# Packing the third part of the experts' gate and up products

## The diff under test

The third part's products are divided otherwise. The gate weights' tile now holds 352 gate columns and 32 up columns behind them, so that the third gate product has 128 columns: 96 of gate and the first 32 of up. The other 64 up columns are multiplied in two halves of 250 rows, the first into partitions 0 to 63 of the up bank and the second into partitions 64 to 127. VectorE gathers the third part of `hidden` with five instructions where there was one: 32 partitions of 500 elements, and four of 32 partitions and 250 elements. An expert's gate and up weights come by four DMAs where there were two.

```diff
+GATE_UP_LOADS = 4
+
 def load_expert_gate_up(sp, ins, m, e, s):
-    load_gate_up(sp, m.expert_w[s], ins["w_gate"][bass.ds(e, 1), :, :].rearrange("o d f -> (o d) f"),
-                 ins["w_up"][bass.ds(e, 1), :, :].rearrange("o d f -> (o d) f"), m.gate_up_loaded[s])
+    wg, wu, _ = m.expert_w[s]
+    gate = ins["w_gate"][bass.ds(e, 1), :, :].rearrange("o (k p) f -> p (o k) f", p=128)
+    up = ins["w_up"][bass.ds(e, 1), :, :].rearrange("o (k p) f -> p (o k) f", p=128)
+    for dst, src in ((wg[:, :, 0:F], gate), (wu[:, :, 0:256], up[:, :, 0:256]),
+                     (wg[:, :, F:F + 32], up[:, :, 256:288]), (wu[:, :, 256:F - 32], up[:, :, 288:F])):
+        sp.dma_start(dst, src).then_inc(m.gate_up_loaded[s], 16)
...
         def gate_up(e, s, use, f):
             if f == 0:
-                pe.wait_ge(m.gate_up_loaded[s], use * 32 + 32)
+                pe.wait_ge(m.gate_up_loaded[s], use * (16 * GATE_UP_LOADS) + 16 * GATE_UP_LOADS)
...
             for wt, bank in ((w[s][0], gp[q]), (w[s][1], up[q])):
                 for k in range(KH):
-                    last = nc.tensor.matmul(bank[0:FN[f], 0:CAP], wt[:, k, 128 * f:128 * f + FN[f]],
-                                            xT[s][:, k, :], start=k == 0, stop=k == KH - 1)
+                    if f < NF - 1 or wt is w[s][0]:
+                        last = nc.tensor.matmul(bank[:, 0:CAP], wt[:, k, 128 * f:128 * f + 128],
+                                                xT[s][:, k, :], start=k == 0, stop=k == KH - 1)
+                        continue
+                    for c in range(2):
+                        last = nc.tensor.matmul(bank[64 * c:64 * c + 64, 0:CAP // 2],
+                                                wt[:, k, 256:320],
+                                                xT[s][:, k, CAP // 2 * c:CAP // 2 * (c + 1)],
+                                                start=k == 0, stop=k == KH - 1)
             last.then_inc(gu_done, 1)
...
         def hidden(e, s, f):
...
-            nc.vector.tensor_tensor(hid[s][0:FN[f], f, :], sg[q][0:FN[f], :], up[q][0:FN[f], 0:CAP],
-                                    ALU.mult).then_inc(hid_done, 1)
+            if f < NF - 1:
+                nc.vector.tensor_tensor(hid[s][:, f, :], sg[q][:, :], up[q][:, 0:CAP],
+                                        ALU.mult).then_inc(hid_done, 1)
+                return
+            nc.vector.tensor_tensor(hid[s][0:32, f, :], sg[q][0:32, :], gp[q][96:128, 0:CAP], ALU.mult)
+            for c in range(2):
+                cols = slice(CAP // 2 * c, CAP // 2 * (c + 1))
+                for r in range(2):
+                    rows = slice(32 + 32 * r, 64 + 32 * r)
+                    last = nc.vector.tensor_tensor(hid[s][rows, f, cols], sg[q][rows, cols],
+                                                   up[q][64 * c + 32 * r:64 * c + 32 * r + 32, 0:CAP // 2],
+                                                   ALU.mult)
+            last.then_inc(hid_done, 1)
...
-        m.expert_w = [mlp_weights(nc, ctx, f"expert{s}") for s in range(2)]
+        m.expert_w = [(sb(f"expert{s}_gate", [128, KH, F + 32]), sb(f"expert{s}_up", [128, KH, F - 32]),
+                       sb(f"expert{s}_down", [128, len(FN), D])) for s in range(2)]
```

## The computation

```python
def _mlp(h, wg, wu, wd):
    return jax.nn.silu(h @ wg) * (h @ wu) @ wd
...
E = 16                                              # experts; D = 256, F = 352
C = int(np.ceil(CAP_FACTOR * NK / E))               # 500 rows for each expert
expert_inputs = jnp.zeros((E, C, d), x.dtype).at[idx_flat, pos_c].add(x_pair)
expert_outputs = jax.vmap(_mlp)(expert_inputs, w_gate, w_up, w_down)
gathered = expert_outputs[idx_flat, pos_c] * (vals_flat * within)[:, None]
output_tokens = gathered.reshape(N, K, d).sum(axis=1)
return x + _mlp(x, sw_gate, sw_up, sw_down) + output_tokens.reshape(b, s, d)
```

## Where the time went without the edit

| what | value |
|---|---|
| median of 3 runs | 1054.74 us (1051.41 to 1056.43) |
| the profiled execution: time, span | 1051.6 us, 1049.9 us |
| TensorE busy over the span | 960.6 us, 91% |
| TensorE busy from 800 to 840 us, and from 960 to 1000 us | 40.00 us of 40, and 40.00 us of 40 |
| VectorE busy in the same two stretches | 8.18 us and 8.15 us |
| granted TensorE clock in both | 1.00 |
| DMA engines' share in both | 0.44 and 0.48 |
| GpSimd waiting for VectorE's `y`, 770 to 1040 us | 48.5 us, 16 waits, longest 13.7 us |

### Its profile

How to read it: one execution, slowest core, us unless ns; L and a number is a source line. 1 busy time by engine, 2 the same in 40 slices (tenths; PEclk the granted TensorE clock), 3 DMA queues, 4 the chain that set the end, 5 groups by cost and what they waited for, 6 DMA issues and landing times. The chain is left out here.

```text
span 1049.9 us, 20937 instructions
## 1 busy us (share of the span) xinstructions
PE 960.6 (91%) x7428; PEld 652.0 (62%) x7428; DVE 613.3 (58%) x1890; ACT 506.7 (48%) x934; POOL 578.4 (55%) x875
## 2 busy tenths in 40 slices
PE   3489999999999999999999838999899999999993
PEld 1366777777777777777776526666556566565562
DVE  4277878787878777777877656898512222122121
ACT  0357676767676676767675437676111211111110
POOL 1545666565656565656564452565704554655645
PEclk9699999999999999999999877999999999999997
DMA  6164443535353535443544002221124354665422
GB/s 200 55 170 126 123 131 107 146 103 135 95 151 101 138 104 137 118 130 97 134 113 129 28 19 84 64 79 42 44 92 105 84 122 109 115 144 117 107 64 22
DMA packets 100830, 109.76 MB, mean 105 GB/s; under 512 B 32488, under 2 KB 87680, under 8 KB 100730
## 3 DMA queue, kind: packets, MB, share of 16 engines
q1 hardware_dynamic: 68576, 99.79, 34.0%
q0 software_dynamic: 30720, 7.92, 5.5%
q10 hardware_dynamic: 1434, 0.75, 0.3%
HBM read 70.60 MB, written 44.71 MB: 110 GB/s over the span
## 5 line engine op out<-in xcount | busy, mean ns | idle before, releaser
L688 DVE TENSOR_REDUCE score_max<-max_ring 100x1 f32<-100x361 f32 x512 | 265.7, 526 | 114.4 <-PE max_ring L1015 114.1
L538 POOL TENSOR_TENSOR q_stacked<-minus_max_T,quarter_rows_bf 32x800 bf16<-32x800 bf16 x64 | 97.1, 1518 | 182.5 <-ACT minus_max_T L879 182.5
L841 ACT ACTIVATE probs<-scores 121x800 f32<-121x800 f32 x189 | 158.0, 836 | 37.1 <-PE scores L1036 35.1
L1015 PE MATMUL max_ring<-k_stacked,q_stacked 96*100 96x361 bf16 x512 | 166.0, 329 | 2.6 <-DVE score_max L688 1.9
L1700 POOL DMA_INDIRECT out<-y,output_row x64 | 126.7, 1980 | 26.4 <-issue 26.4
L1784 ACT ACTIVATE expert_silu<-gate_psum 128x500 f32<-128x500 f32 (+1 forms) x48 | 28.1, 586 | 209.9 <-PE up_psum L1737 209.9
L1814 DVE TENSOR_TENSOR hidden<-expert_silu,up_psum 128x500 f32<-128x500 f32 (+1 forms) x48 | 32.3, 674 | 154.8 <-ACT expert_silu L1784 154.8
L1064 PE MATMUL sum_bank<-probs,v 120*32 120x100 f32 (+1 forms) x3072 | 106.4, 256 | 5.5 <-ACT probs L841 5.2
L1036 PE MATMUL scores<-q_stacked,k_stacked 128*121 128x200 bf16 x756 | 101.4, 257 | 0.0
L1064 PEld LDWEIGHTS sum_bank<-probs,v 120*32 120x32 f32 (+1 forms) x3072 | 63.6, 109 | 58.5 <-ACT probs L841 36.5
L1002 PE MATMUL ring<-wv,ctx_over_std_T 128*120 128x256 f32 (+1 forms) x384 | 97.7, 378 | 0.0
(11 more groups left out here) (205 smaller groups left out, 1704.2 us busy)
## 6 DMA issues: line engine op xcount, KB each, us to landing
k_stacked<-k_rows SPq DMA_DIRECT2D x96, 180.5 KB, 3.4
k_rows<-k_hi_and_lo SPq DMA_DIRECT2D x32, 361.0 KB, 3.0
ctx_raw<-in_ctx SPq DMA_DIRECT2D x32, 360.0 KB
q_stacked<-q_of_pairs_rows SPq DMA_DIRECT2D x96, 100.0 KB, 2.7
expert_rows_weighted<-zeros SPq DMA_DIRECT2D x16, 503.9 KB
rows<-expert_rows_weighted SPq DMA_DIRECT2D x16, 503.9 KB
q_of_pairs_rows<-q_of_pairs SPq DMA_DIRECT2D x32, 200.0 KB, 1.9
expert_gate<-in_w_gate SPq DMA_DIRECT2D x16, 352.0 KB, 5.9
```

Of the source, the lines that this page charges most:

```text
L538: nc.gpsimd.tensor_tensor(qt[b % 4][MAX, slots(k), :, :], mT[MAX, :].unsqueeze(1).to_broadcast([32, HH, LQ]) .rearrange("p (g i) q -> p g ...
L688: nc.vector.reduce_max(mx[b % 2][:, h:h + 1], mring[h % 2][0:LQ, 0:LK], axis=X).then_inc(max_emptied[h % 2], 1)
L841: nc.scalar.activation(probs[u % 2][0:KN[u % KT], :, :].rearrange("p (c h) q -> p c (h q)", c=2), score_banks(b, u)[0:KN[u % KT], :, 0:4 * ...
L1015: nc.tensor.matmul(mring[i][0:LQ, 0:LK], qt[b % 4][ALL, 2 * g + k, i, :], kt[b % 4][ALL, 2 * g + k, :], start=True, stop=True).then_inc(ma ...
```

## Expected

TensorE, busy without a gap from 800 to 1000 us, was taken as the bound. Saving 9 to 13 us on the halves less 1 to 2 us of VectorE waits gave about 10 us less: 1044.5 us, between 1039 and 1053.

## Measured

The edit saved 0.55% of the run time.

| | before | after |
|---|---|---|
| median, 13 runs each | 1052.43 us | 1046.57 us (1042.65 to 1050.27) |
| ratio to before, 95% interval | | 0.9945 (0.993 to 0.9961) |
| span of the profiled execution | 1049.9 us | 1046.8 us |

The runs of the kernel before were repeated beside the changed one, hence 1052.43 us and not the 1054.74 us of its first three. The kernel is 5.9 us faster by the medians.

The account below looks back on a forecast made before the run.

Parts of the forecast that it names:

- TensorE sets the pace from 800 to 1000 us: TensorE is busy without a gap there, so a stretch taken off its stream shortens the span if its inputs come in time.
- what the halves save: Third part's up product: two column halves overlap 1.5 to 2 times, saving 0.55 to 0.84 us per expert, 9 to 13 over 16.
- The row for it: Attention's 16 instructions of 100 rows, four column groups, 30 ns each against 84 ns, read as overlapping 2.8 times.
- VectorE's price: Third part of hidden: five instructions take 2.2 us instead of one of 671 ns, costing 1 to 2 us in all.
- a late load of weights as lost time: Hidden would end at 838.04, the down weight load begins at 837.94: a wait of 0 to 0.2 us an expert.
- the four loads would land in time: An expert's gate and up weight loads grow from two to four with shorter runs, but have nearly an expert's time.
- GpSimd's scatters would leave slack: Scatters waited 48.5 us for y in all, about 3 us an expert; the shorter period eats that only in part.
- The way in which the forecast said the time could end slower: VectorE's small instructions each cost nearly 0.67 us, hidden ends 1.2 us late per expert, about 1064 us; chance of slower 0.05.

## Review

### Why the prediction was right about the direction and the range, and where its sum was too large

The forecast was 1044.5 us, 10 us less; the kernel became 5.9 us faster by the medians, at 1046.57 us. That it ended only 2.1 us from the forecast is in part luck: the kernel before, put at 1054.74 us by its first three runs, has a median of 1052.43 us over 13.

The main cause of the gain: the third part's up product runs as two halves on two column groups at the same time. With both halves in one column group, and everything else as in the changed kernel, the time was 1.0067 of that before and an expert's period 16.47 us; with two groups it is 15.63 us, and before the change it was 16.11 us. The overlap saves 0.84 us an expert.

The main cause of the shortfall: of these 0.84 us the passage from weights of 128 columns to weights of 64 and back takes 0.35 us. With the same instructions ordered so that the passage there and back comes twice an expert, the period grew from 15.63 to 15.98 us; the gain was gone (1.0014 of the time before, 0.9992 to 1.0037, with a lower clock in the last down product of its profile as well). With both halves in one column group the two products beside them last 1.78 us as well, so the passage is paid with one group as with two. Short streams alone do not do it: the transposes before the change, eight instructions of 125 rows on 128 columns, fill 0.86 us (830.79 to 831.65), which at the 0.42 us for 500 rows is 0.84 us of streaming. What remains is 0.48 us an expert.

Point by point:

- That TensorE sets the pace from 800 to 1000 us, and that what leaves its stream there leaves the span, held: in both stretches of 40 us it is busy throughout after the change too, and the 0.48 us that the third part and the product behind it take less is the 0.48 us by which the period shrank.
- The step that was mis-sized is what the halves save. It was put at 0.55 to 0.84 us an expert, 9 to 13 us over 16. The upper end was right for the overlap by itself: with the product made twice, eight more instructions of 250 rows cost 0.84 us, half of 1.67 us. The net was 0.48 us, some 7.9 us up to the last third part, because the passage between widths, 0.35 us an expert, had no term in the sum.
- The row for it had been there and was probably misread. In attention 16 instructions of 100 rows in four column groups fill 0.48 us. This was read as a rate, an overlap of 2.8 over four groups. Four at a time they would need 4 times 84 ns, 0.34 us; the other 0.14 us fits the same late load, a fixed cost for each passage. There too the first load begins only with its matmul, both at 300.67. In attention itself this was not tried.
- The Trainium skill's page "TensorEngine Tiling (Array Packing)", section Tiling Modes, under Key Properties, says that tiles load and multiply in parallel, and that changing the tiling mode, rather than just the tile, drains TensorE. The trace agrees with both: eight more instructions of the halves cost 0.84 us, a full overlap, and on either side of the halves the first load begins only with its own matmul (835.09 and 835.09, 836.08 and 836.09). The price here is 0.35 us for the way there and back. The run with both halves in one column group fits the page's distinction too: it changed the width but used a single group, and had the same gaps.
- VectorE's price was put at 2.2 us for the five instructions and 1 to 2 us in all, spread over the experts as waits of 0 to 0.2 us. The five take 2.38 us, and the sum is 1.7 us, but it is paid once, so that the agreement of the sum is luck: with a single instruction in their place, which leaves out the gathering, the period stays at 15.63 us. The forecast counted a late load of weights as lost time. In the middle experts the load for down does wait for `hidden`, but still starts 0.29 us ahead of its matmul (839.25 and 839.54), so nothing is lost. In the last expert no next gate and up product covers the work, and `y` comes 1.70 us later.
- The ledger of the expert stage by the two profiles: 7.89 us won up to the last third part, 1.70 us given back behind it, 6.19 us in all, against 5.9 us by the medians and about 10 us in the forecast.
- That the four loads would land in time, and that GpSimd's scatters would leave slack, held: TensorE has no wait for a load in the middle experts, and GpSimd still waits 42.7 us for `y`, where it waited 48.5 us.
- The way in which the forecast said the time could end slower, small VectorE instructions at nearly 0.67 us each, did not come about: they take 0.41 us.

### What to carry to other kernels

Splitting a narrow product into two column groups that run together halved its stream here, but count one fixed price for each passage to the narrower weights and back (0.35 us here, against 0.84 us won), and keep products of one width together. When a short group of instructions in a trace gives a rate, work out first what full overlap would take, and look whether the rest is a cost paid once for the group. Work moved to an engine with slack is free only where other work stands behind it: look at the last pass of a loop by itself.

### What the runs showed of the hardware that was not expected

A passage from weights of 128 columns to weights of 64 leaves the weight load uncovered, even when only one column group is used, while the passage from 128 to 96 columns before the change did not: there the gate product of 128 columns that follows the third part starts 1.67 us after the up product of 96 columns, four times 0.42 us, with no gap. VectorE's instruction on 32 partitions takes as long as on 96 (0.68 and 0.67 us for 500 elements).

In the last expert TensorE stands idle for 3.14 us ahead of its last down product, behind VectorE's five instructions; before the change it was 1.43 us. In the profiled executions of two experiments the granted clock was at 0.50, the 1.2 GHz level, in a part of that product: with the widths changed four times an expert it took 8.57 us, and with the halves' product made twice 7.08 us. In those of the changed kernel and with both halves in one column group, after 3.14 and 3.11 us of idleness, the clock stayed at 1.00 and the product took 5.43 us. Whether the idleness brought the lower clock is not shown. If it did, VectorE's work at the end can cost more than the 1.70 us counted above, and one profile of each kernel does not tell how often.
